# A state-space layer and a code-book feed-forward layer on one core: GpSimd fetches a quarter of the up rows in ten tiles instead of seven, with other pacing and a fourth buffer for down rows

## The chip, the cores and the metric

One core of one Trainium2 chip runs the kernel. The metric is the device time of one execution in microseconds (us). Before the change the median of three runs is 1306.84 us (1305.21 to 1307.73).

## What is computed

The input x has 2048 tokens of 512 values. A first part (`_L0_attn_ref`) projects it to 64 channels, runs four layers (layer norm, silu, a long convolution written as a recurrence, a 256-wide feed-forward) and projects back; the result is added to x and normalized. The second part, where the change is made, is a gated feed-forward whose weights are stored as indices into a code book of 8192 rows of 8 values:

```
Wg = codebook[idx_gate].reshape(1376, 512)
Wu = codebook[idx_up].reshape(1376, 512)
Wd = codebook[idx_down].reshape(512, 1376)
h = silu(x @ Wg.T) * (x @ Wu.T)
out = layernorm(x + h @ Wd.T)
```

## The kernel before

**Tiles.** The 1376 inner rows are cut into ten full tiles of 128 rows and one of 96. Each tile has two *units* of weights: unit 2k holds the gate rows and unit 2k+1 the up rows of tile k. A weight tile has 64 code-book entries for each of its rows.

**Rows picked by TensorE.** Most gate and up rows are not fetched by address but picked by matmul. The work is cut into *quads* of four entries for each of 128 rows. For a quad SP broadcasts the indices (`spread_parts`, line 301, into a ring of five `bc`), VectorE turns their low part into a one-hot (`one_hots`, four instructions), TensorE multiplies it with the code book in eight matmuls (`candidates`, line 710), and VectorE masks the result by the high part (`choose`). Each unit has four *rounds* (turns) of four quads (parts); `add_up` (line 729) sums a finished round with matmuls by `adder`, one 32-column strip for each part, into bank 3 or 4. After the last round ScalarE and VectorE copy the unit to a ring of four `w`.

**Rows fetched by GpSimd.** GpSimd fetches all down rows with indirect DMAs (`gather_down`, line 419): one gather brings one entry of 8 values for 128 rows, so that a tile of down rows takes 64 gathers (48 for the last). They land in a ring of three `stage_down`. In the up units of tiles 3 to 9 (`POOLED`) GpSimd also fetches the entries of the fourth part, 16 gathers to a unit (`gather_up`, line 404) into the single buffer `stage_up`; these units have four rounds of only three quads, and `turn_up` (line 746) turns the fetched rows into the fourth strip with four matmuls ahead of the last round's sum. There are 324 quads and 688 + 112 = 800 gathers.

**Order.** Everything is an order written out by hand, in which each engine waits on counters. Quads 0 to 7 are made in the set-up, and two quads in each of the 16 items of the first part (`quads_in`). From quad 40 on the ten stretches of `quads_of(k)` follow (29 quads in the first four, then 28): in stretch k TensorE puts tile k's gate and up products (`hidden`) and, in odd stretches, the down products of two tiles between the candidates, and at slot 3 or 4 it turns tile k's down rows (`turn_down`). The quads of stretch k are those of tile k+1 and part of the next. What stands below is called the tile stage.

**GpSimd's pacing.** The first three tiles of down rows and the first up unit are fetched in bursts of five or six gathers (`BURSTS`), each burst waiting until all before it have landed. From the fourth tile on `in_step` (line 393) ties gathers to quads: 1 to 3 gathers for a quad, after its candidates or after a round's sum. An up unit's gathers also wait until the up unit before it has been summed, since `stage_up` is one buffer, and a down tile's wait until the tile three before has been turned.

Of the kernel before, what the change touches and what calls it, by code (L numbers as in the profile page):

```python
# [25 lines left out]
def build(nc, a, out):  # L26
# [25 lines left out]
    def parts_in(unit):  # L52

        return 3 if unit in POOLED else 4

    ORDER = [(unit, n, part) for unit in range(2 * TILES) for n in range(ROUNDS) for part in range(parts_in(unit))]
# [10 lines left out]
    OVER = 8  # L67
    BCS = 5
    RING = 3
# [13 lines left out]
    TURN_LAST = 20  # L83
    FIRST_DOWN = 13
# [20 lines left out]
    def quads_in(t):  # L105

        return range(EARLY + 2 * t, EARLY + 2 * t + 2)
# [8 lines left out]
    def quads_of(k):  # L116

        first = AHEAD_QUADS
        for n in range(k + 1):
            most = min(ALL_QUADS, sum(unit < 2 * n + WRING for unit, _, _ in ORDER) + OVER)  # L120
            left = FULL - n
            count = min(most - first, -(-(ALL_QUADS - first) // left))
            if n == k:
                return range(first, first + count)
            first += count

    def gathers_at(quad):

        place = 3 if ends_round(quad) else ORDER[quad][2]
        for k in range(1, FULL - 1, 2):  # L130
            if quad in quads_of(k)[FIRST_DOWN:FIRST_DOWN + NT]:
                return AT_SUMS[place]
            if quad in quads_of(k):
                return AT_PAIR[place]
        return AT_QUAD[place]
# [4 lines left out]
    def round_of(quad):  # L140

        unit, n, _ = ORDER[quad]
        return ROUNDS * unit + n

    def ends_round(quad):

        unit, n, part = ORDER[quad]
        return part == parts_in(unit) - 1

    def ends_unit(quad):  # L150

        return 0 <= quad and ends_round(quad) and ORDER[quad][1] == ROUNDS - 1

    def sums_at(quad):

        return ends_round(quad - 2)
# [16 lines left out]
    with ctx:  # L173
# [15 lines left out]
        idx_down = sb("idx_down", [P, KT, INNER // CS], I32)  # L189
# [86 lines left out]
        def wd_of(k):  # L276
# [3 lines left out]
            first_index_in index_in index_down_in index_up_in idx_cleared first_split idx_split rows_in x_in0 x_in1 x_in2 x_in3 w_in bout_in book_in  # L280
# [6 lines left out]
            up_in down_in0 down_in1 down_in2 turned_down w_hi w_lo gate_made up_made gate_silu product act_hi_made act_lo_made  # L287
# [8 lines left out]
        def _(sp):  # L296
# [4 lines left out]
            def spread_parts(quad):  # L301

                unit, turn_n, part = ORDER[quad]
                n, slot = unit // 2, unit % 2 * UNIT + ROUNDS * part + turn_n
# [13 lines left out]

            sp.dma_start(raw[:, 0, 0:JG], ig[0:P, :]).then_inc(s["first_index_in"], 16)
            sp.dma_start(raw[:, 0, JG:JP], iu[0:P, :]).then_inc(s["first_index_in"], 16)  # L320
            sp.dma_start(idx_down[:, :, :], idn).then_inc(s["index_down_in"], 16)
# [22 lines left out]
            for n, unit in enumerate(POOLED):  # L344
                tile = unit // 2
                last_part = iu[tile * P:(tile + 1) * P, :].rearrange("p (q j) -> p q j", q=KT)[:, :, JD - ROUNDS:JD]
                sp.dma_start(idx_up[:, n, :].rearrange("p (q j) -> p q j", q=KT), last_part).then_inc(s["index_up_in"], 16)
# [7 lines left out]
            for quad in range(EARLY, ALL_QUADS):  # L355
                spread_parts(quad)
# [6 lines left out]
        def _(pool):  # L363
# [22 lines left out]
            pool.wait_ge(s["index_down_in"], 16)  # L386

            steps = [quad for quad in range(AHEAD_QUADS + FIRST_STEP, ALL_QUADS) for n in range(gathers_at(quad))]

            steps = iter(steps + KT * JD * [ALL_QUADS - 1])  # L390
            begun_at = [None]

            def in_step():


                quad = next(steps)
                if quad != begun_at[0]:
                    if sums_at(quad):
                        pool.wait_ge(s["summed"], round_of(quad - 2) + 1)
                    else:  # L400
                        pool.wait_ge(s["candidates"], quad + 1)
                begun_at[0] = quad

            def gather_up(n):
                if n == 0:
                    pool.wait_ge(s["index_up_in"], 16 * len(POOLED))
                else:

                    pool.wait_ge(s["summed"], ROUNDS * (list(POOLED)[n - 1] + 1))
                for j in range(JD):  # L410
                    if n:
                        in_step()
                    elif j and j in BURSTS:
                        pool.wait_ge(s["up_in"], 16 * j)
                    pool.indirect_dma_start(stage_up[:, j * CS:(j + 1) * CS], None, a["L0_ffn_codebook"],  # L415
                                            bass.IndirectOffsetOnAxis(ap=idx_up[:, n, j:j + 1], axis=0)
                                            ).then_inc(s["up_in"], 16)

            def gather_down(k, q):
                columns = JD if k < FULL else REST // CS  # L420
                begun = q * columns
                for j in range(columns):
                    if k >= RING:
# [1031 lines left out]
```

## Time and profile before

| | |
|---|---|
| median of 3 runs | 1306.84 us |
| the profiled execution | 1303.51 us |
| its span in the trace | 1301.5 us |
| mean granted TensorE clock | 0.981 of full speed |
| TensorE busy | 95% of the span |
| VectorE busy | 81% |
| ScalarE busy | 20% |
| GpSimd busy | 65%, 815 instructions |

Busy time is the union of an engine's instructions over the span. DMA-issuing instructions of SP and ScalarE are not counted as busy, but GpSimd's gathers are, since GpSimd itself prepares them; the time until the data has landed is longer than the instruction. In the slices of the span one digit is a fortieth of it, 32.5 us, and gives the busy share in tenths. In the rows of groups the second number after the bar is the mean duration of one instruction in ns, and what stands after the second bar is the idle time ahead of the group's instructions, with what ended it.

### The profile page before, as it was taken

How to read it: one execution, taken by the hardware profiler on the slowest of the kernel's cores; microseconds unless marked ns; L12 is line 12 of the kernel's file. 1: busy time of each engine (PE TensorE's matmuls, PEld its weight loads, DVE VectorE, ACT ScalarE, POOL GpSimd, SP SyncE). 2: the span in 40 equal slices, each digit the busy share in tenths (PEclk: the TensorE clock that was granted, in tenths of full speed). 3: DMA queues.
4: the chain of work that ended last, by engine and by line, in shares of the span. 5: the costliest groups of instructions: out<-in, count | busy, mean ns of one | idle time of the engine just before them, and what ended most of it. 6: DMA issues, size and time to landing. Idle time of an engine off the chain costs nothing.

```text
span 1301.5 us, 16670 instructions
## 1 busy us (share of the span) xinstructions
PE 1241.4 (95%) x5467; PEld 864.9 (66%) x5467; DVE 1052.6 (81%) x2290; ACT 262.4 (20%) x395; POOL 850.0 (65%) x815
## 2 busy tenths in 40 slices
PE   6868999979999999999999999999999999999998
PEld 4534444436777777777777777776777776778876
DVE  3998999868988778878778878777878777879845
ACT  2325676674000000000000000000000000000025
POOL 3566656666677777777766777566777666777700
PEclk8978999989999999999999999999999999999999
DMA  9322222201334323343323433323333323334303
GB/s 216 55 68 52 59 51 52 51 3 36 97 94 93 68 69 87 90 92 83 71 59 84 92 87 83 73 61 76 92 89 84 71 60 78 90 76 87 67 1 130
DMA packets 97291, 98.54 MB, mean 76 GB/s; under 512 B 50797, under 2 KB 55669, under 8 KB 97206
## 3 DMA queue, kind: packets, MB, share of 16 engines
q1 hardware_dynamic: 67572, 89.16, 23.6%
q0 software_dynamic: 25600, 3.33, 7.7%
q10 hardware_dynamic: 4034, 4.98, 1.3%
q8 instruction: 45, 0.74, 0.2%
q14 instruction: 40, 0.33, 0.1%
HBM read 92.50 MB, written 4.90 MB: 75 GB/s over the span
## 4 chain that ended last, share of the span: by engine, by line
PE 87%; DVE 8%; issue 2%; ACT 1%; SPq 1%; DMA 1%; DVEq 0%; ACTq 0%
PE cand L684 46%; PE bank L684 40%; DVE one_hot L1076 3%; DVE work L1060 1%; DMA book_in<-in_L_ffn_codebook 1%; DVE small L1060 1%; DVE chosen L1094 1%; PE cand L860 1%; SPq L325 0%; ACT x L537 0%; PE bank L951 0%; DVE x L1060 0%; DVE tab L1060 0%; ACT x1t_hi L541 0%; DVE work L1321 0%
## 5 line engine op out<-in xcount | busy, mean ns | idle before, releaser
L428 POOL DMA_INDIRECT stage_down<-in_L_ffn_codebook,idx_down x688 | 726.9, 1057 | 335.9 <-issue 185.3
L684 PE MATMUL cand<-one_hot,book 128*128 128x512 f32 (+1 forms) x2592 | 665.7, 399 | 17.1 <-DVE one_hot L1076 17.1
L1076 DVE TENSOR_SCALAR one_hot<-bc,low_of 128x512 fp32r<-128x512 uint16 (+1 forms) x1296 | 545.3, 482 | 116.7 <-PE cand L684 114.6
L684 PEld LDWEIGHTS cand<-one_hot,book 128*128 128x128 f32 x2592 | 477.8, 189 | 206.4 <-issue 61.8
L1094 DVE SCALAR_TENSOR_TENSOR chosen<-bc,high_of,cand 128x512 f32<-128x512 uint16 (+1 forms) x324 | 235.1, 726 | 10.8 <-PE bank L684 7.5
L684 PE MATMUL bank<-x1t_hi,w 128*128 128x512 f32 (+1 forms) x704 | 242.0, 399 | 0.0
L415 POOL DMA_INDIRECT stage_up<-in_L_ffn_codebook,idx_up x112 | 121.0, 1080 | 51.0 <-issue 30.4
L684 PEld LDWEIGHTS bank<-x1t_hi,w 128*128 128x128 f32 (+1 forms) x704 | 130.2, 185 | 33.2 <-issue 2.1
L684 PE MATMUL bank<-x1t_lo,w 128*128 128x512 f32 (+1 forms) x352 | 138.8, 394 | 0.0
L630 ACT ACTIVATE prod<-bank 128x512 f32<-128x512 f32 (+1 forms) x44 | 26.3, 598 | 390.7 <-PE bank L684 390.7
L637 ACT ACTIVATE act_hi<-prod 128x512 fp32r<-128x512 f32 x40 | 25.3, 632 | 335.4 <-DVE prod L1060 335.4
L684 PE MATMUL bank<-chosen,adder 128*32 128x512 f32 (+1 forms) x648 | 91.9, 594 | 0.0
L684 PE MATMUL bank<-wd,act_hi 128*128 128x512 f32 x272 | 85.1, 394 | 1.6 <-DVE x L1060 1.6
L1060 DVE TENSOR_TENSOR x<-x,bank 128x512 f32<-128x512 f32 x76 | 51.7, 681 | 31.8 <-PE bank L684 31.8
L684 PEld LDWEIGHTS bank<-x1t_lo,w 128*128 128x128 f32 (+1 forms) x352 | 65.2, 185 | 16.7 <-issue 1.4
L684 PEld LDWEIGHTS bank<-wd,act_hi 128*128 128x128 f32 x272 | 50.9, 188 | 14.2 <-DVE x L1060 2.4
L684 PE MATMUL bank<-wd,act_lo 128*128 128x512 f32 x136 | 53.6, 394 | 0.0
L1060 DVE TENSOR_TENSOR prod<-prod,bank 128x512 f32<-128x512 f32 (+1 forms) x44 | 29.9, 679 | 22.7 <-PE bank L684 22.7
L491 ACT ACTIVATE w<-bank 128x512 fp32r<-128x512 f32 (+1 forms) x22 | 12.9, 588 | 148.7 <-PE bank L684 148.6
L684 PE MATMUL bank<-work,w2t 128*128 128x512 f32 x64 | 34.8, 670 | 5.4 <-issue 5.4
L684 PE MATMUL bank<-work,mean_p 64*128 64x512 f32 x72 | 30.1, 693 | 8.6 <-issue 7.8
L684 PEld LDWEIGHTS bank<-chosen,adder 128*32 128x32 f32 x648 | 13.7, 108 | 29.7 <-issue 25.6
(179 smaller groups left out, 755.6 us busy)
## 6 DMA issues: line engine op xcount, KB each, us to landing
bc<-index_parts SPq DMA_DIRECT2D x292, 256.0 KB, 3.2
stage_down<-in_L_ffn_codebook,idx_down POOLq DMA_INDIRECT x688, 2.8
bc<-index_parts_rest SPq DMA_DIRECT2D x32, 192.0 KB, 3.2
x<-in_L_attn_x ACTq DMA_DIRECT2D x4, 1024.0 KB, 10.8
out_x<-x SPq DMA_DIRECT2D x16, 256.0 KB, 2.0
stage_up<-in_L_ffn_codebook,idx_up POOLq DMA_INDIRECT x112
index_parts<-parts_t SPq DMA_DIRECT2D x20, 32.0 KB, 1.9
w_in<-in_L_attn_W ACTq DMA_DIRECT2D x2, 256.0 KB, 8.4
```

Source lines behind the costliest of these rows:

```text
L415: pool.indirect_dma_start(stage_up[:, j * CS:(j + 1) * CS], None, a["L0_ffn_codebook"], bass.IndirectOffsetOnAxis(ap=idx_up[:, n, j:j + 1] ...
L428: pool.indirect_dma_start(stage_down[k % RING][:, q, j * CS:(j + 1) * CS], None, a["L0_ffn_codebook"], bass.IndirectOffsetOnAxis(ap=idx_do ...
L491: act.activation(w[unit % WRING][:, 0, :, 0:nw], bank[3 + unit % 2][:, 0:KT * nw].rearrange("p (q n) -> p q n", q=KT), ACT.Copy).then_inc( ...
L630: act.activation(prod[0:n, c % 2, :], bank[0][0:n, :], ACT.Silu).then_inc(s["gate_silu"], 1)
L637: act.activation(act_of(k)[0][0:n, c * C:(c + 1) * C], prod[0:n, c % 2, :], ACT.Copy).then_inc(s["act_hi_made"], 1)
L684: return pe.matmul(dst, lhs, rhs, start=start, stop=stop)
L860: done = pe.transpose(turned_x1[tile % 2][:, k * P:(k + 1) * P], x[:, tile, k * P:(k + 1) * P], ident[:, :])
L1060: return v.tensor_tensor(o, x0, x1, op)
L1076: done = v.tensor_scalar(one_hot[quad % 2][:, q, 0:nw], bc[quad % BCS][:, 0:nw], low_of[:, q:q + 1], None, ALU.is_equal)
L1094: v.scalar_tensor_tensor(chosen[quad % CHOSEN][:, 0:nw], bc[quad % BCS][:, nw:2 * nw], high_of[:, 0:1], cand[cand_of(quad)][:, 0:nw], ALU. ...
```

## The change

- `POOLED` now holds the up units of all ten full tiles. What GpSimd fetches of a unit is no longer one part in each round but one whole turn (16 entries for 128 rows, still 16 gathers): a pooled unit has three rounds of four quads. There are 312 quads and 688 + 160 = 848 gathers.
- `turn_up` puts the 16 fetched entries into the first eight rows of each of the four strips: 16 matmuls of 8 columns instead of four of 32, ahead of the last of the three sums.
- GpSimd's order is a list, `GATHERS`. The bursts' waits are gone. Up unit 1 (U1, the second) now stands ahead of down tiles 1 to 3, and like all later ones it waits until the up unit before it has been summed.
- `in_step` lets two or three gathers begin at each quad's candidates, from the ninth quad of the tile stage on.
- A fourth `stage_down`; `idx_down` becomes a ring of five tiles that SP refills (`refill`, one small DMA in each of six stretches).
- The up indices are kept by two VectorE copies (`keep_up`) instead of seven SP loads.
- The items of the first part take three quads in two items instead of four; the tile stage begins at quad 32 and has 28 quads in each of its ten stretches.

```diff
-    ROUNDS = 4
-    POOLED = {2 * k + 1: ahead for k, ahead in zip(
-        range(3, FULL), ((3, 0), (5, 3), (6, 2), (7, 1), (8, 0), (8, 3), (9, 2)))}
-    ORDER = [(unit, n, part) for unit in range(2 * TILES) for n in range(ROUNDS) for part in range(parts_in(unit))]
+    TURNS, PARTS = 4, 4
+    POOLED = [2 * k + 1 for k in range(FULL)]
+    GATHERS = "U0 D0 U1 D1 D2 D3 U2 D4 U3 D5 U4 D6 U5 D7 U6 D8 U7 D9 U8 D10 U9".split()
+    def turns_of(unit):
+        return range(1, TURNS) if unit in POOLED else range(TURNS)
+    ORDER = [(unit, turn, part) for unit in range(2 * TILES) for turn in turns_of(unit) for part in range(PARTS)]
...
-    RING = 3
+    RING = 4
+    IRING = RING + 1
...
-    BURSTS = (0, 6, 11)
-    AT_QUAD, AT_PAIR, AT_SUMS = (1, 2, 2, 3), (2, 2, 2, 3), (3, 2, 3, 3)
-    FIRST_STEP = 13
-    AHEAD_QUADS = EARLY + 2 * ITEMS
+    AHEAD_QUADS = EARLY + 3 * ITEMS // 2
+    REFILL = 12
+    AT_QUAD = (2, 3, 2, 3)
+    FIRST_STEP = 8
...
-        return range(EARLY + 2 * t, EARLY + 2 * t + 2)
+        first = EARLY + 3 * (t // 2) + 2 * (t % 2)
+        return range(first, first + 2 - t % 2)
...
+            begins = [quad for quad in range(AHEAD_QUADS + FIRST_STEP, ALL_QUADS) for n in range(AT_QUAD[quad % PARTS])]
+            paced = [0]
             def in_step():
+                quad = begins[paced[0]]
+                if paced[0] == 0 or begins[paced[0] - 1] != quad:
+                    pool.wait_ge(s["candidates"], quad + 1)
+                paced[0] += 1
+
+            def gather_up(k):
+                pool.wait_ge(s["index_up_kept"], 1 if k == 0 else 2)
+                if k:
+                    pool.wait_ge(s["summed"], rounds_through(POOLED[k - 1]))
+                for j in range(JD):
+                    if k > 1:
+                        in_step()
+                    pool.indirect_dma_start(stage_up[:, j * CS:(j + 1) * CS], None, a["L0_ffn_codebook"],
+                                            bass.IndirectOffsetOnAxis(ap=idx_up[:, k, j:j + 1], axis=0)
+                                            ).then_inc(s["up_in"], 16)
+
+            def gather_down(k):
+                pool.wait_ge(s["index_down_in"], 16 * (1 + max(0, k - RING)))
+                if k >= RING:
+                    pool.wait_ge(s["turned_down"], k - RING + 1)
...
             def turn_up(unit):
-                pe.wait_ge(s["up_in"], 16 * JD * (list(POOLED).index(unit) + 1))
+                pe.wait_ge(s["up_in"], 16 * JD * (POOLED.index(unit) + 1))
                 for q in range(KT):
-                    mm(bank[3 + unit % 2][P - SUB:P, q * P:(q + 1) * P], stage_up[:, q * SUB:(q + 1) * SUB], ident[:, :])
+                    for part in range(PARTS):
+                        column = (PARTS * q + part) * CS
+                        mm(bank[3 + unit % 2][part * SUB:part * SUB + CS, q * P:(q + 1) * P], stage_up[:, column:column + CS], ident[:, :],
+                           False, False)
```

The order on GpSimd's queue before, from its last set-up instruction on; an `x64` on a `stage_down` row is one tile of down rows, an `x16` on a `stage_up` row one up unit:

```order
L384 AFFINE_SELECT adder<-adder 128x8
L428 DMA stage_down<-in_L_ffn_codebook,idx_down 128x8 x192
L415 DMA stage_up<-in_L_ffn_codebook,idx_up 128x8 x16
L428 DMA stage_down<-in_L_ffn_codebook,idx_down 128x8 x176
L415 DMA stage_up<-in_L_ffn_codebook,idx_up 128x8 x16
L428 DMA stage_down<-in_L_ffn_codebook,idx_down 128x8 x48
L415 DMA stage_up<-in_L_ffn_codebook,idx_up 128x8 x16
```

The same place now:

```order
L374 AFFINE_SELECT adder<-adder 128x8
L395 DMA stage_up<-in_L_ffn_codebook,idx_up 128x8 x16
L408 DMA stage_down<-in_L_ffn_codebook,idx_down 128x8 x64
L395 DMA stage_up<-in_L_ffn_codebook,idx_up 128x8 x16
L408 DMA stage_down<-in_L_ffn_codebook,idx_down 128x8 x192
L395 DMA stage_up<-in_L_ffn_codebook,idx_up 128x8 x16
L408 DMA stage_down<-in_L_ffn_codebook,idx_down 128x8 x64
L395 DMA stage_up<-in_L_ffn_codebook,idx_up 128x8 x16
```

Three tiles of down rows stood ahead of the first up unit, and none of them waited for TensorE. Now one tile stands there; the other three stand behind the second up unit and with it behind its wait for the first one's sums. Later on an up unit comes with every 64 down gathers.

TensorE's queue at the end of an up unit in an odd stretch of the tile stage, before:

```order
L684 MATMUL cand<-one_hot,book 128x512 x8
L684 MATMUL bank<-wd,act_hi 128x512 x2
L684 MATMUL bank<-wd,act_lo 128x512
L684 MATMUL bank<-wd,act_hi 128x512 x2
L684 MATMUL bank<-wd,act_lo 128x512
L684 MATMUL bank<-ident,stage_up 32x128 x4
L684 MATMUL bank<-chosen,adder 32x512 x3
L684 MATMUL cand<-one_hot,book 128x512 x8
```

and now:

```order
L659 MATMUL cand<-one_hot,book 128x512 x8
L659 MATMUL bank<-wd,act_hi 128x512 x2
L659 MATMUL bank<-wd,act_lo 128x512
L659 MATMUL bank<-wd,act_hi 128x512 x2
L659 MATMUL bank<-wd,act_lo 128x512
L659 MATMUL bank<-ident,stage_up 8x128 x16
L659 MATMUL bank<-chosen,adder 32x512 x4
L659 MATMUL cand<-one_hot,book 128x512 x8
```

The `stage_up` matmuls, which wait for the unit's 16 gathers, are 16 instead of four, stand ahead of a sum of four strips instead of three, and occur ten times instead of seven. All later candidates stand behind them.

## Rows read from the trace of the kernel before

**Rows 1.** The page: TensorE and GpSimd busy, and GpSimd by slices.
```profile
PE 1241.4 (95%) x5467; PEld 864.9 (66%) x5467; DVE 1052.6 (81%) x2290; ACT 262.4 (20%) x395; POOL 850.0 (65%) x815
...
POOL 3566656666677777777766777566777666777700
```

**Rows 2.** Groups of instructions: the down gathers.
```profile
L428 POOL DMA_INDIRECT stage_down<-in_L_ffn_codebook,idx_down x688 | 726.9, 1057 | 335.9 <-issue 185.3
```

**Rows 3.** Timeline of GpSimd, idle VectorE: start, length, instruction, idle before.
```profile
257.78 0.95 POOL L428 DMA_INDIRECT stage_down<-in_L_ffn_codebook,idx_down  x1 [0.30 <-issue]
259.03 0.94 POOL L428 DMA_INDIRECT stage_down<-in_L_ffn_codebook,idx_down  x1 [0.30 <-issue]
```

**Rows 4.** Stretches: GpSimd busy (gathers), TensorE clock, DMA share, GB/s.
```profile
90.00:252.00 162.00, 103.59 (x94) 0.97 0.23 54
420.00:520.00 100.00, 77.75 (x74) 1.00 0.32 75
520.00:620.00 100.00, 78.06 (x73) 1.00 0.39 88
```

**Rows 5.** DMA issues: the median time from a down gather's issue to landing.
```profile
stage_down<-in_L_ffn_codebook,idx_down POOLq DMA_INDIRECT x688, 2.8
```

**Rows 6.** One tile's instructions: the up gathers, first and last start.
```profile
L415 POOL DMA_INDIRECT stage_up<-in_L_ffn_codebook,idx_up x112: 938/1008/2245, 340.0 to 1127.6; - x112
```

**Rows 7.** Timeline of VectorE in an item of the first part.
```profile
139.43 1.67 DVE L1076 TENSOR_SCALAR one_hot<-bc,low_of 128x512 fp32r<-128x512 uint16 x4
141.02 0.68 DVE L1060 TENSOR_TENSOR work<-h,work 128x512 f32<-128x512 f32 x1
...
146.01 0.73 DVE L1094 SCALAR_TENSOR_TENSOR chosen<-bc,high_of,cand 128x512 f32<-128x512 uint16 x1
146.67 0.68 DVE L1060 TENSOR_TENSOR w<-bank,w 128x512 fp32r<-128x512 f32 x1
```

**Rows 8.** Timeline of TensorE: item 14 begins, quad 40's candidates, quad 94's sum.
```profile
228.63 0.28 PE L684 MATMUL bank<-work,turn 128*128 128x1 f32 x2
...
307.47 2.10 PE L684 MATMUL cand<-one_hot,book 128*128 128x512 f32 x8
...
486.81 2.03 PE L684 MATMUL cand<-one_hot,book 128*128 128x512 f32 x8
```

**Rows 9.** Timeline of TensorE: pooled units 7 (whole), 9, 11, 13, 17, 19.
```profile
580.29 0.73 PE L684 MATMUL bank<-ident,stage_up 128*32 128x128 f32 x5
...
581.75 2.11 PE L684 MATMUL cand<-one_hot,book 128*128 128x512 f32 x8
...
687.10 0.73 PE L684 MATMUL bank<-ident,stage_up 128*32 128x128 f32 x5
...
773.24 0.73 PE L684 MATMUL bank<-ident,stage_up 128*32 128x128 f32 x5
...
879.68 0.73 PE L684 MATMUL bank<-ident,stage_up 128*32 128x128 f32 x5
...
1074.51 0.73 PE L684 MATMUL bank<-ident,stage_up 128*32 128x128 f32 x5
...
1161.96 0.73 PE L684 MATMUL bank<-ident,stage_up 128*32 128x128 f32 x5
```

**Rows 10.** Timeline of TensorE: a plain round's sum, and the candidates behind it.
```profile
482.47 1.07 PE L684 MATMUL bank<-chosen,adder 128*32 128x512 f32 x8
483.47 2.12 PE L684 MATMUL cand<-one_hot,book 128*128 128x512 f32 x8
```

**Rows 11.** Timeline of TensorE: the same four matmuls ahead of and behind an idle time.
```profile
262.77 1.98 PE L684 MATMUL bank<-work,w2t 128*128 128x512 f32 x4
...
271.82 1.11 PE L860 MATMUL cand<-ident,x 128*128 128x128 f32 x4 [3.12 <-ACT x L537]
...
274.87 3.54 PE L684 MATMUL bank<-work,w2t 128*128 128x512 f32 x4
```

**Rows 12.** Waits: GpSimd's down gathers, on landings of earlier gathers.
```profile
POOL stage_down L428 <- DMA stage_down<-in_L_ffn_codebook,idx_down: 77.3, 35, 7.5
```

More of the change, by code:

```diff
@@ L116, in quads_of @@
     def quads_of(k):
[L118 to L135, printed above, removed]
+        per_tile = (ALL_QUADS - AHEAD_QUADS) // FULL
+        return range(AHEAD_QUADS + per_tile * k, AHEAD_QUADS + per_tile * (k + 1))
     def unit_of(quad):
@@ L140, in round_of, with rounds_through @@
     def round_of(quad):
-        unit, n, _ = ORDER[quad]
-        return ROUNDS * unit + n
+        return quad // PARTS
+    def rounds_through(unit):
+        return sum(len(turns_of(u)) for u in range(unit + 1))
     def ends_round(quad):
-        unit, n, part = ORDER[quad]
-        return part == parts_in(unit) - 1
+        return quad % PARTS == PARTS - 1
     def ends_unit(quad):
-        return 0 <= quad and ends_round(quad) and ORDER[quad][1] == ROUNDS - 1
-    def sums_at(quad):
-        return ends_round(quad - 2)
+        return 0 <= quad and ends_round(quad) and ORDER[quad][1] == TURNS - 1
     def rows_in(unit):
@@ L301, in spread_parts @@
             def spread_parts(quad):
-                unit, turn_n, part = ORDER[quad]
-                n, slot = unit // 2, unit % 2 * UNIT + ROUNDS * part + turn_n
+                unit, turn, part = ORDER[quad]
+                n, slot = unit // 2, unit % 2 * UNIT + TURNS * part + turn
                 nw = width(quad)
@@ L355, in _ @@
             for quad in range(EARLY, ALL_QUADS):
+                for k in range(IRING, TILES):
+                    if quad == quads_of(k - IRING)[REFILL]:
+                        refill(k)
                 spread_parts(quad)
@@ L393, in in_step @@
             def in_step():
[L396 to L406, printed above, removed]
-                else:
[L409 to L417, printed above, removed]
@@ L486, in keep_picked @@
                 nw = rows_in(unit)
-                act.wait_ge(s["summed"], ROUNDS * (unit + 1))
+                act.wait_ge(s["summed"], rounds_through(unit))
                 if unit >= WRING:
@@ L917, in _ @@
             for t in range(ITEMS):
-                quad, second = quads_in(t)
+                quads = quads_in(t)
                 if t % NC:
@@ L931, in _ @@
                     back(t - 3)
-                candidates(quad)
+                candidates(quads[0])
                 if t >= 2:
                     spread(t - 2)
-                candidates(second)
-                add_up(quad - 1)
-                add_up(second - 1)
+                for quad in quads[1:]:
+                    candidates(quad)
+                for quad in quads:
+                    add_up(quad - 1)
             def turn_down(k, n):
@@ L1295, in _ @@
                 l, c = divmod(t, NC)
-                quad, second = quads_in(t)
+                quads = quads_in(t)
                 if c:
@@ L1301, in _ @@
                     add_mixed(t - 1)
-                one_hots(quad + 1)
+                one_hots(quads[0] + 1)
                 v.wait_ge(s["rs1_made"], t + 1)
@@ L1326, in _ @@
                 tt(d, g, tab[:, l, :], ALU.mult).then_inc(s["damped"], 1)
-                choose(quad)
-                one_hots(second + 1)
-                choose(second)
+                choose(quads[0])
+                for quad in quads[1:]:
+                    one_hots(quad + 1)
+                    choose(quad)
             for b in range(2):
```

81 lines of the change are left out of this document (36 added, 45 removed).

## The prediction

> **What bounds the kernel now.** I began with the page: TensorE is busy 95% of the span, so it seems the only bound, and GpSimd with 65% seems to have room [rows 1]. The second reading is wrong, and the prediction hangs on it. The 65% count only the gathers' own durations, 1.06 us each [rows 2]. The timeline of GpSimd shows what a gather takes of its queue: from one start to the next 1.25 us where nothing is waited for and VectorE is idle, 0.94 to 0.95 us of instruction and 0.30 us ahead of it [rows 3]. In the stretches of the tile stage where GpSimd never waits, 74 and 73 gathers fit into 100 us, so 1.35 and 1.37 us each; in the first part the mean duration is 103.59 / 94 = 1.10 us, with the 0.30 us 1.40 [rows 4]. So 800 gathers take about 800 x 1.36 = 1088 us of queue. They have to be begun in time: the last up gather of before begins at 1127.6 [rows 6] and TensorE turns it at 1161.96 [rows 9]. TensorE bounds the kernel only because GpSimd starts at the beginning and is some 30 us early at the end.
>
> **The change, part by part** (times on the span of the profiled execution, 1301.5 us).
>
> *First part: 8 quads fewer.* VectorE is packed there. A quad costs it 1.59 us of one-hots (139.43 to 141.02) and 0.66 us of mask (146.01 to 146.67), 2.25 us [rows 7]. Bounds for the 8: 18 us if VectorE sets every item, nothing if the idle times that TensorE gets bring its clock from 2.4 to 1.2 GHz: behind one of 3.12 us four matmuls took 3.54 instead of 1.98 us [rows 11]. I take 2.0 us a quad, near VectorE's rate, since VectorE was the packed engine: 16 us off. Quad 40's place in the program, 307.47 [rows 8], is reached at 291.5.
>
> *GpSimd's 105 us of idleness.* U0 and D0 are 80 gathers, done at about 9 + 80 x 1.3 = 113 us (1.3 lies between the 1.25 and 1.40 above; nothing hangs on it). Then the queue stops: U1 waits until unit 1 is summed, and D1 to D3 stand behind it. Unit 1 ends with quad 27, which is summed when item 13 ends. Item 14 begins at 228.63 [rows 8]; seven of the shortened items are over by then, so 228.6 - 7 x 2.0 + 2 (sum and turning) = 217. Of before's cost for this I count nothing as regained: the bursts' waits of 77.3 us [rows 12] lay in the time that is now idle anyway, up to 217, or between there and the tile stage, and go by the sum below.
>
> *The first late up unit.* From 217 on U1, D1, D2, D3, U2 are 16 + 192 + 16 = 224 gathers. To the end of the items (at 252 in before, where the first of rows 4 ends; now 252 - 16 = 236) 19 / 1.40 = 14 of them; to 291.5, with VectorE mostly idle, 55.5 / 1.25 = 44. In the tile stage they take 1.37 us. TensorE wants U2 at the end of unit 5, at slot 25 of the second stretch, 54 quads into the tile stage. At that slot TensorE stood in before just ahead of 486.81 [rows 8]; now 486.8 - 16 + 1 (for turning U1) = 472. Until then another 180.5 / 1.37 = 132 gathers; 34 are left. With TensorE stopped VectorE stops too, so they take 1.25 us: 42 us. The last one lands 2.8 us after its issue [rows 5]; that makes 516. **TensorE stands still for 44 us**, and every later candidate is queued behind that wait.
>
> *From U2 to U8, six intervals.* Each has 64 down and 16 up gathers, 80 x 1.37 = 110 us. TensorE's own interval between pooled units was in turn 106.8, 86.1 and 106.4 us, and 194.8 us for units 13 to 17, so about 87 or 106.5 [rows 9], long where most of the down products lie. It loses one sum of a round in the short ones (1.0 us [rows 10]); turning costs more. Turning four matmuls added 1.46 - 1.00 = 0.46 us [rows 9, 10]; the 16 narrower ones lie between the same 0.46 us (four strips side by side) and four times that, 1.8 us. I take 1.0, and -0.5 us for an interval in all. A standstill brings the clock down for a while: 3.54 against 1.98 us for four matmuls and 1.11 us for the transposes ahead [rows 11]; I put 3 us on every interval. So TensorE has 90 or 109 us of work. In a short interval GpSimd does 90 / 1.37 = 66 gathers beside it and 14 at 1.25 alone: 108 us. In a long one 109.5 us. Three of each: 652.5 us. U8 lands at 516 + 652.5 = 1168.5. As a test, 704 gathers from 217 on: (1168.5 - 217 - 1.5) / 704 = 1.35 us each.
>
> *The rest.* Behind the turning of unit 17 before had 1301.5 - 1074.5 = 227 us [rows 9]. Now 227 + 3 - 0.5 = 229.5: U9 comes 64 gathers later (88 us, TensorE needs 90), with no new wait. The end is at 1398.
>
> *Edits at nothing.* The two copies of up indices are 0.5 us of VectorE at most, in the set-up. The refills of `idx_down` go through SP's queue behind loads made five quads ahead, and wait for down tiles that landed a stretch before; if that cover were gone, the broadcasts behind them would be late. The fourth down buffer removes a wait that GpSimd, being late, would never come to. The pacing by quads has the same fate: the ninth quad's permission is given long before U2's first gather, and U9's permissions reach to quad 264, near where TensorE then is.
>
> **The sum**: -16 (first part), +44 (U2), then GpSimd's intervals in place of TensorE's, 652.5 against 1074.5 - 486.8 = 588, so +64.5, +1 turning U1, +2.5 behind unit 17: 1301.5 + 96 = 1397.5, the 1398 above but for rounding. The profiled execution took 2.0 us more than its span and is 3.3 us below the median of the three runs, so I expect a median of **1403 us**, 7.4% slower.
>
> **A rule against the rows.** The Trainium skill (DMA: Bandwidth & Descriptors, Anatomy of one DMA) puts nearly all of a GpSimd DMA's fixed 2 us down to completion and says that many descriptors can be emitted before their generation costs something. By it 48 gathers more would cost the queue next to nothing; here rows 3 show 1.25 us for each even without a wait. The skill's GPSIMD Engine Reference (Key points) says that GpSimd shares its SBUF interfaces with some VectorE instructions; rows 3 and 4 agree in that the spacing is 1.25 us beside an idle VectorE and 1.35 to 1.40 beside a busy one.
>
> **Rivals.**
> 1. *GpSimd keeps up, and the kernel is faster.* The queue would have to issue denser than rows 3 show, once no burst waits cut it. Place: U2 to U8. It decides at the spacing with which 704 gathers fit between 217 and the time at which TensorE would want U8 unhindered, 472 + 3 x 86.5 + 3 x 106 = 1050: (1050 - 217) / 704 = 1.18 us. Price: -16 us in the first part and 588 - 578 = 10 us in the intervals, so 1301.5 - 26 + 1 = 1276.5, as a median 1282. For it: the 0.30 us ahead of each gather carries no named cause. Against it: it stands there in runs of gathers that wait for nothing. The skill's rule above would lead here. Chance 0.04.
> 2. *GpSimd is the bound, but at its floor.* If what stretches gathers beside VectorE vanished with new timing, 704 x 1.25 = 880: U8 at 1098.5, the end at 1328, a median of 1333. Against it: the one-hots are as many for a quad as before, and the rows are from stretches just like the new ones. Chance 0.03.
> 3. *The second up unit doesn't hold the queue.* If U1's wait were met early (the change would not do there what its order says), GpSimd would go on at 113: U2 at 422, no standstill, and U8 at 422 + 480 x 1.37 = 1080, 30 us behind TensorE. The end: 1311, a median of 1316. The count waited for is seven rounds, reached with quad 27, so chance 0.02. It shows that most of the loss hangs on the idle 105 us, and a third on 80 gathers for a stretch of 28 quads.
>
> **How the numbers follow.** My forecast has 0.91. Its own range: with 1.33 us for each of the 704 gathers U8 lands at 1155 and the median is 1389.5; with 1.40, the first part's spacing, at 1204 and 1439; a first part that saves 8 us less moves both the start and the end by about 8, and the turning's bounds move little, since GpSimd is the bound. Cases beyond 1434 and below 1380 within the forecast I put at 0.08 together, the rivals at 0.09. So 1380 to 1434 holds the rest. Over 0.2%, about what a measurement of this kernel can tell, on the faster side lies rival 1 alone: 0.04; no change 0.01, for a spacing just above 1.18; slower 0.95.
>
> **What would show it.** Right: GpSimd idle from about 113 to 217, then gathers without a gap to about 1260; TensorE waiting for landings of `stage_up` for about 44 us near 472, and for 10 to 20 us in every second stretch; some 108 us between the turnings of pooled units, alternation gone; a digit 9 or 8 in GpSimd's slices; a lower granted clock at the standstills. Wrong: a spacing below 1.2 us, turnings 87 and 106 us apart, or waits on the chain that name one-hots or `stage_down`.

## The result, and the profile after

The changed kernel takes 1404.18 us, the median of four runs (1402.97 to 1406.09), against 1306.71 before (also four runs, 1305.21 to 1307.73): a ratio of 1.0748 (95% interval 1.0730 to 1.0767). It is 97.5 us slower; 1403 was predicted.

| | before | after |
|---|---|---|
| the profiled execution | 1303.51 us | 1404.62 us |
| its span | 1301.5 us | 1402.8 us |
| mean granted TensorE clock | 0.981 | 0.942 |

The page of the kernel after, the lines that answer to [rows 1, 2]:

```profile
PE 1221.2 (87%) x5611; PEld 856.2 (61%) x5611; DVE 1027.3 (73%) x2232; ACT 262.5 (19%) x395; POOL 891.3 (64%) x863
...
PE   6869999799999509949999967999985998999998
...
POOL 6772004777777777777777777777777777770000
...
L408 POOL DMA_INDIRECT stage_down<-in_L_ffn_codebook,idx_down x688 | 729.4, 1060 | 209.6 <-issue 201.4
```

TensorE has 20 us less to do and the program lasts 101 us longer. GpSimd's slices hold two zeros near the start, and from there a 7 almost to the end: with 0.3 us of issue ahead of every gather, a 7 is a GpSimd that never rests. Its share of busy time even fell, from 65% to 64%. TensorE has four holes (50, 4, 67 and 85 in its slices), the standstills of 49, 20, 18 and 20 us that come below. The view of waits of the kernel after (engine, line, what was waited for: us in total, times, the longest) names the standstills of TensorE and of GpSimd:

```profile
PE bank L659 <- DMA stage_up<-in_L_ffn_codebook,idx_up: 114.9, 8, 49.0
POOL stage_up L395 <- PE bank L659: 104.9, 1, 104.9
```

GpSimd's own is seen in its timeline of the kernel after:

```profile
117.40 0.94 POOL L408 DMA_INDIRECT stage_down<-in_L_ffn_codebook,idx_down  x1 [0.30 <-issue]
223.20 0.94 POOL L395 DMA_INDIRECT stage_up<-in_L_ffn_codebook,idx_up  x1 [104.86 <-PE bank L659]
```

GpSimd has done its 80th gather at 118.3 and stands until TensorE has summed unit 1. The timeline of TensorE of the kernel after has that sum, and the turnings of U0 and of U2 to U8:

```profile
220.48 1.06 PE L659 MATMUL bank<-ident,stage_up 128*8 128x128 f32 x32
221.35 1.04 PE L659 MATMUL bank<-chosen,adder 128*32 128x512 f32 x8
222.32 0.38 PE L659 MATMUL bank<-work,turn 128*128 128x1 f32 x2
...
522.91 1.90 PE L659 MATMUL bank<-ident,stage_up 128*8 128x128 f32 x32 [49.03 <-DMA stage_up<-in_L_ffn_codebook,idx_up]
524.57 1.88 PE L659 MATMUL bank<-chosen,adder 128*32 128x512 f32 x8
526.38 2.13 PE L659 MATMUL cand<-one_hot,book 128*128 128x512 f32 x8
...
632.42 1.89 PE L659 MATMUL bank<-ident,stage_up 128*8 128x128 f32 x32 [20.42 <-DMA stage_up<-in_L_ffn_codebook,idx_up]
...
741.42 1.90 PE L659 MATMUL bank<-ident,stage_up 128*8 128x128 f32 x32 [2.17 <-DMA stage_up<-in_L_ffn_codebook,idx_up]
...
848.55 1.89 PE L659 MATMUL bank<-ident,stage_up 128*8 128x128 f32 x32 [18.08 <-DMA stage_up<-in_L_ffn_codebook,idx_up]
...
958.21 1.06 PE L659 MATMUL bank<-ident,stage_up 128*8 128x128 f32 x32 [1.90 <-DMA stage_up<-in_L_ffn_codebook,idx_up]
...
1066.03 1.89 PE L659 MATMUL bank<-ident,stage_up 128*8 128x128 f32 x32 [20.38 <-DMA stage_up<-in_L_ffn_codebook,idx_up]
...
1175.15 1.06 PE L659 MATMUL bank<-ident,stage_up 128*8 128x128 f32 x32 [2.27 <-DMA stage_up<-in_L_ffn_codebook,idx_up]
```

Every up unit from U2 on is late. From turning to turning it is 109.5, 109.0, 107.1, 109.7, 107.8 and 109.1 us, where before 87 and 106.5 alternated [rows 9]: TensorE has taken GpSimd's beat. An interval that was short before now ends with 18 to 20 us of standstill, a long one with 2.

The stretches of the kernel after (length, then busy us and instructions of PE, PEld, DVE, ACT and POOL, granted clock, DMA share, GB/s) give the price of a gather, as [rows 3, 4] did:

```profile
252.00:296.00 44.00, 36.09 (x130) 18.05 (x128) 34.55 (x82) 32.00 (x58) 33.34 (x36) 0.92 0.09 4
300.00:470.00 170.00, 169.34 (x799) 125.07 (x799) 142.74 (x294) 12.03 (x20) 132.49 (x124) 1.00 0.36 83
476.00:520.00 44.00, 0.00 (x0) 0.00 (x0) 0.00 (x0) 0.00 (x0) 33.34 (x36) 0.53 0.08 4
523.00:1175.00 652.00, 581.32 (x2760) 427.54 (x2759) 468.34 (x954) 40.35 (x66) 505.73 (x481) 0.95 0.33 72
```

In the tile stage, beside working engines, a gather takes 170 / 124 = 1.37 us of the queue; in the standstill, with every other engine idle, 44 / 36 = 1.22; over the six intervals, which hold both, 652 / 481 = 1.355. But between 252 and 296 us, ahead of the tile stage, it takes 1.22 us too, with VectorE busy for 79% of the time: a busy VectorE is not enough to make a gather slow (more on it below). In the standstill the granted clock is 0.53, the level of 1.2 GHz.

### The profile page after: what moved, and what is told of

The parts are those of the page before. It is cut to its first block, busy times and chain, and to the rows that moved or that the text cites. A ratio compares the mean times of both kernels' runs of the same rounds, so it can differ in the third digit from the quotient of the medians.

```text
span 1402.8 us, 16907 instructions
## 1 busy us (share of the span) xinstructions
PE 1221.2 (87%) x5611; PEld 856.2 (61%) x5611; DVE 1027.3 (73%) x2232; ACT 262.5 (19%) x395; POOL 891.3 (64%) x863
## 4 chain that ended last, share of the span: by engine, by line
PE 49%; POOL 30%; issue 10%; DVE 6%; DMA 3%; SPq 1%; ACT 1%; DVEq 0%; POOLq 0%; ACTq 0%
PE cand L659 26%; PE bank L659 23%; POOL stage_down L408 21%; POOL stage_up L395 9%; DVE one_hot L1060 2%; DMA stage_up<-in_L_ffn_codebook,idx_up 2%; DVE work L1039 1%; DMA book_in<-in_L_ffn_codebook 1%; DVE work L1307 1%; DVE chosen L1078 1%; SPq L316 0%; ACT work L558 0%; DVE small L1039 0%; DMA bc<-index_parts 0%; PE bank L930 0%
## 5 line engine op out<-in xcount | busy, mean ns | idle before, releaser
L659 PE MATMUL cand<-one_hot,book 128*128 128x512 f32 (+1 forms) x2496 | 643.4, 400 | 18.4 <-DVE one_hot L1060 18.4
L1060 DVE TENSOR_SCALAR one_hot<-bc,low_of 128x512 fp32r<-128x512 uint16 (+1 forms) x1248 | 523.8, 481 | 101.1 <-PE cand L659 99.6
L659 PEld LDWEIGHTS cand<-one_hot,book 128*128 128x128 f32 x2496 | 463.6, 190 | 196.8 <-issue 57.2
L1078 DVE SCALAR_TENSOR_TENSOR chosen<-bc,high_of,cand 128x512 f32<-128x512 uint16 (+1 forms) x312 | 226.2, 725 | 145.1 <-PE bank L659 141.0
L395 POOL DMA_INDIRECT stage_up<-in_L_ffn_codebook,idx_up x160 | 159.8, 999 | 158.5 <-PE bank L659 104.9
L659 PE MATMUL bank<-ident,stage_up 128*8 128x128 f32 x320 | 14.8, 344 | 114.9 <-DMA stage_up<-in_L_ffn_codebook,idx_up 114.9
L659 PE MATMUL bank<-chosen,adder 128*32 128x512 f32 (+1 forms) x624 | 85.1, 618 | 0.6 <-DVE chosen L1078 0.6
L659 PEld LDWEIGHTS bank<-ident,stage_up 128*8 128x8 f32 x320 | 9.6, 107 | 120.7 <-issue 119.2
```

The costliest lines, as they stand in the source:

```text
L659: return pe.matmul(dst, lhs, rhs, start=start, stop=stop)
L1060: done = v.tensor_scalar(one_hot[quad % 2][:, q, 0:nw], bc[quad % BCS][:, 0:nw], low_of[:, q:q + 1], None, ALU.is_equal)
L1078: v.scalar_tensor_tensor(chosen[quad % CHOSEN][:, 0:nw], bc[quad % BCS][:, nw:2 * nw], high_of[:, 0:1], cand[cand_of(quad)][:, 0:nw], ALU. ...
```

## The experiments

The theory is that of the prediction: GpSimd's queue is the bound, by two things together, the stop at U1 and 80 gathers for a stretch of 28 quads. The rivals that these rows leave are that one of the two would do it alone, and that something else in the change (the 16 narrow matmuls, the new sums, the refills) costs as well. Two kernels leave something out: in `e2_fewer_gathers` and `e3_both` the fourth quarter of the down rows of tiles 4 to 10 isn't fetched, and the products are formed with what lies in the buffer; all instructions of the other engines remain. The first four ran beside the kernel before at 1304.89 us (median of seven runs), the other four beside it at 1305.83 (25 runs).

**e1: the stop taken away by order alone.**

```diff
-    GATHERS = "U0 D0 U1 D1 D2 D3 U2 D4 U3 ...".split()
+    GATHERS = "U0 D0 D1 D2 U1 D3 U2 D4 U3 ...".split()
```

> The changed kernel with D1 and D2 moved ahead of the second up unit (U0 D0 D1 D2 U1 D3 U2 ...), so that GpSimd's queue isn't held by the wait for unit 1's sums; nothing else differs. Theory (GpSimd's queue is the bound, 1.355 us a gather): no idle time of GpSimd near 118 to 222; U2 is fetched at about 8.7 + 304 x 1.355 = 421, 50 us ahead of TensorE's place at 474; U3 to U6 are in time, U7 comes at 963 against 946 and U8 at 1072 against 1068, so two small standstills of about 17 and 4 us; the end is 1072 + 228 = 1300, a median of 1302 to 1306, like the kernel before. Rival (the loss comes from the work itself: 16 narrow matmuls, more gathers beside VectorE, the first part): moving the gathers changes little, above 1370.

Measured: 1313.11 us (1312.24 to 1315.01), 1.0075 of before (1.0056 to 1.0093). The edit gives back 91 us (1404.2 - 1313.1) of the 97.5, and GpSimd's idle time is gone, so the stop at U1 is the larger part of the cause. But I was 7 us low. The turnings of U5, U7 and U8 in TensorE's timeline of e1:

```profile
756.47 1.06 PE L659 MATMUL bank<-ident,stage_up 128*8 128x128 f32 x32 [0.61 <-DMA stage_up<-in_L_ffn_codebook,idx_up]
...
973.19 1.90 PE L659 MATMUL bank<-ident,stage_up 128*8 128x128 f32 x32 [19.28 <-DMA stage_up<-in_L_ffn_codebook,idx_up]
1082.61 1.06 PE L659 MATMUL bank<-ident,stage_up 128*8 128x128 f32 x32 [1.93 <-DMA stage_up<-in_L_ffn_codebook,idx_up]
```

GpSimd falls behind by degrees, is overtaken at U5 and costs TensorE 25.6 us in five waits. U8 was expected at 1072 and came at 1082.6. I had used 1.355 us a gather, the mean of the six intervals of the changed kernel. The timeline of GpSimd of e1, whose first gather begins at 8.48, has the last gathers of U2, U5 and U8:

```profile
426.14 0.94 POOL L395 DMA_INDIRECT stage_up<-in_L_ffn_codebook,idx_up  x1 [0.30 <-issue]
...
753.58 1.15 POOL L395 DMA_INDIRECT stage_up<-in_L_ffn_codebook,idx_up  x1 [0.30 <-issue]
...
1078.55 0.94 POOL L395 DMA_INDIRECT stage_up<-in_L_ffn_codebook,idx_up  x1 [0.30 <-issue]
```

Over all 784 gathers it is (1079.5 - 8.5) / 784 = 1.366 us, which makes 8.6 us of the 10; most of the rest is the landing of the last one, which I had left out. The first 304 took 1.377 us each, the 240 up to U5, beside a TensorE that waits 0.6 us, 1.364, and the 240 up to U8, with standstills, 1.354. So the mean was too low in two ways: it held standstills, and it left out all that lies ahead of U2, which makes 6.7 us. Why the gathers are dearest there isn't shown.

**e2: the stop kept, the surplus of gathers taken away.** A stretch then has 64 gathers, 88 us of the queue, where TensorE needs 87 to 106.

```diff
-                for q in range(KT):
+                for q in range(KT if k < RING else KT - 1):
                     for j in range(JD if k < FULL else REST // CS):
```

(and the three waits on landings count accordingly).

> The changed kernel without the last 16 of the 64 down gathers of each tile from the fifth on (12 of 48 in the last): the fourth quarter of those down rows is left out, and what an earlier tile left in the buffer is used in its place. The stop at U1 stays. Theory: the standstill at U2 stays at 49 us, since D1 to D3 are whole; from then on 64 gathers take 87 us, less than TensorE's own 87 to 106 us, so the turnings of pooled units are 87 and 106 us apart in turn again, with waits of 0 to 3 us; U8 at 523 + 578 = 1101, the end at 1329, a median of 1328 to 1334. Rival (TensorE and VectorE are slowed by something else in each stretch): still near 108 us for each interval, about 1400.

Measured: 1332.46 us (1330.99 to 1334.12), 1.0218 (1.0199 to 1.0238), as expected. In the timeline of TensorE of e2 one standstill is left:

```profile
524.57 1.68 PE L663 MATMUL bank<-ident,stage_up 128*8 128x128 f32 x28 [47.89 <-DMA stage_up<-in_L_ffn_codebook,idx_up]
613.54 1.06 PE L663 MATMUL bank<-ident,stage_up 128*8 128x128 f32 x32
718.72 1.06 PE L663 MATMUL bank<-ident,stage_up 128*8 128x128 f32 x32
```

Behind it the intervals are TensorE's own again, 89 and 105 us (87.4 and 105.2 in turn from there on). So the beat of 109 us was that of 80 gathers, and nothing in the turning or the sums.

**e3: both.**

> Both edits: D1 and D2 ahead of U1, and 48 instead of 64 down gathers for each tile from the fifth on (the fourth quarter of those down rows is left out). Theory: GpSimd bounds nothing any more, TensorE's own time shows: U2 turned at 474 and U8 at 474 + 578 = 1052, the end at 1279, a median of 1278 to 1285, some 25 us faster than the kernel before; no wait for stage_up over 3 us. Rival (the rest of the change isn't faster by itself): 1300 or more.

Measured: 1282.35 us (1278.37 to 1283.34), 0.9827 (0.9802 to 0.9851), as expected. The timeline of TensorE of e3:

```profile
475.93 1.06 PE L663 MATMUL bank<-ident,stage_up 128*8 128x128 f32 x32
563.31 1.06 PE L663 MATMUL bank<-ident,stage_up 128*8 128x128 f32 x32
668.45 1.06 PE L663 MATMUL bank<-ident,stage_up 128*8 128x128 f32 x32
...
1053.52 1.06 PE L663 MATMUL bank<-ident,stage_up 128*8 128x128 f32 x32
```

No turning waits. This is what the change is worth to TensorE and VectorE if GpSimd costs nothing: 22.5 us. It refutes the rival that another part of the change costs more than it saves. One might object that e3 has fewer gathers, and that gathers slow the other engines down. The stretches of e3 from U2 to U4 and from U6 to U8 answer it:

```profile
475.90:668.40 192.50, 190.72 (x921) 141.42 (x920) 155.88 (x319) 13.46 (x22) 149.52 (x142) 1.00 0.35 81
...
861.00:1053.50 192.50, 190.73 (x921) 141.41 (x920) 156.01 (x319) 13.46 (x22) 124.38 (x116) 1.00 0.34 80
```

In the first GpSimd never rests and begins 142 gathers, in the second it waits at times and begins 116; TensorE and VectorE are as busy in both, and the turnings as far apart, 192.5 us. As long as nobody waits for them, gathers cost the other engines nothing here.

The four kernels form a square: from e3 the surplus alone costs 31 us (e1), the stop alone 50 (e2), both together 122. The 41 us that are missing from the sum of the parts are GpSimd's lead. The timeline of GpSimd of e3 has the last gather of U2:

```profile
428.74 0.94 POOL L399 DMA_INDIRECT stage_up<-in_L_ffn_codebook,idx_up  x1 [0.30 <-issue]
```

With 2.8 us for the landing it is some 44 us ahead of TensorE's turning at 475.9. U2 to U8 is 577.6 us of TensorE's own time (475.93 to 1053.52) and 652.2 of GpSimd's, so the surplus is 74.6 us; less the lead that leaves 31. The stop puts U2's last gather at 522.0 in e2, 93 us later; less the lead that leaves 49. Either alone uses the lead up, and there is only one: both together cost 74.6 + 49 = 124.

**e4: the bursts' waits of U0 and D0 put back**, to find why the set-up had become 3 us longer (below).

```diff
+                    elif k == 0 and j in (6, 11):
+                        pool.wait_ge(s["up_in"], 16 * j)
```

(and the same for D0's landings.)

> The changed kernel with the waits of before's bursts put back for U0 and D0 only (five or six gathers, then wait until all have landed). Those gathers still end ahead of unit 1's sums. Theory on the step that I missed (the set-up takes 3 us longer because gathers without pauses compete with its loads: the book's landing ends VectorE's wait 1.3 us later and the columns' 0.9 us later): the first scan of the first part moves back from 95.1 to about 92 to 93, unit 1's sum from 222 to about 220, and all that hangs on it, so the end is 2 to 3 us earlier, a median of 1401 to 1402.5. Rival (the copies of the up indices and code order cost it): the first scan stays at 95, 1404.

Measured: 1404.23 us (1401.29 to 1409.99), the median of the changed kernel, so no gain can be told. In its profiled execution VectorE's first scan of the first part is at 92.7 instead of 95.1 us, but e1, e2 and e3, which have no such waits, have it at 93.2 to 93.9, though up to there their instructions are those of the changed kernel. Inconclusive: the difference that e4 was to show is about as large as that between one execution and another.

**e5: the kernel before without the bursts' waits**, since 77.3 us of waiting [rows 12] went with the change, and might have been worth something or protected something.

```diff
-                    elif j in BURSTS and begun + j:
-                        pool.wait_ge(s[f"down_in{k}"], 16 * (begun + j))
```

(with the two like it.)

> The kernel before without the waits of its bursts (the first three down tiles and the first up unit are gathered without a pause); everything else as before. Theory: GpSimd's queue isn't the bound there, so being earlier by the bursts' waits wins nothing: 1303 to 1308, with the set-up 1 to 3 us later where gathers compete with the set-up's loads, as in the changed kernel. Rival (the burst waits cost the kernel before something that the change then saved): 1295 or less.

Measured: 1307.11 us (1300.95 to 1311.18, ten runs), 1.0012 (0.9989 to 1.0035): no difference. The view of waits shows where the waiting went, first before, then in e5:

```profile
POOL stage_down L428 <- PE bank L684: 59.8, 36, 4.3
...
POOL stage_down L424 <- PE bank L678: 139.3, 48, 58.1
```

The 77.3 us have moved: GpSimd gets to its later waits on TensorE sooner, and waits there 79.5 us longer. Costing the bursts at nothing was right.

**e8: the stop put into the kernel before**, which has 64 or 80 gathers to a stretch and so some room.

```diff
                         pool.wait_ge(s["turned_down"], k - RING + 1)
+                    if q == 0 and k == 1:
+                        pool.wait_ge(s["summed"], 2 * ROUNDS)
```

> The kernel before with the change's stop alone: GpSimd's second down tile waits until unit 1 has been summed; gathers, quads and all else as before. Theory, by the same arithmetic: GpSimd is idle from about 114 to 218; the two down tiles and the first up unit in bursts then end at about 450 (needed at 580); 192 gathers without a pause to the up unit of tile 4 end at 713, but TensorE is there at 687: a standstill of some 26 us; from then on a cycle is 64 gathers, 88 us, shorter than TensorE's 97, so nothing more is lost beyond 0 to 3 us. A median of 1325 to 1340. Rival 1 (the stop costs nothing with fewer gathers): 1303 to 1308. Rival 2 (the stop by itself costs what the changed kernel lost, about its 105 us of idleness): 1390 or more.

Measured: 1338.67 us (1335.21 to 1341.56), 1.0264 (1.0221 to 1.0306), as expected. The timeline of TensorE of e8 has one standstill, at the second pooled unit:

```profile
716.85 1.25 PE L686 MATMUL bank<-ident,stage_up 128*32 128x128 f32 x5 [27.39 <-DMA stage_up<-in_L_ffn_codebook,idx_up]
```

GpSimd idles 94 us there (126 to 220), and only 27 to 33 of them reach the end: the rest is the lead that the kernel before has. It shows the stop acting alone, in the other kernel.

**e6: a version with fewer gathers.** Eight pooled units, none of them in tiles 0 and 5, so that U1 has nobody to wait for and there are 816 gathers; two quads in every item of the first part.

```diff
-    POOLED = [2 * k + 1 for k in range(FULL)]
-    GATHERS = "U0 D0 U1 D1 D2 D3 U2 D4 U3 D5 U4 D6 U5 D7 ...".split()
+    POOLED = [2 * k + 1 for k in (1, 2, 3, 4, 6, 7, 8, 9)]
+    GATHERS = "D0 D1 U1 D2 D3 U2 D4 U3 D5 U4 D6 D7 U6 D8 ...".split()
...
-    AHEAD_QUADS = EARLY + 3 * ITEMS // 2
+    AHEAD_QUADS = EARLY + 2 * ITEMS
...
-    AT_QUAD = (2, 3, 2, 3)
+    AT_QUAD = (3, 3, 3, 3)
```

> The changed kernel's turn-wise up gathers in eight tiles (1 to 4 and 6 to 9), two quads in each item as before, 28 quads in each stretch, no gather held by unit 1 (order D0 D1 U1 D2 D3 U2 D4 U3 D5 U4 D6 D7 U6 ...), 816 gathers. Theory: at 1.37 us a gather every up unit is in time by 14 us or more, so TensorE bounds it; against before 4 quads (4 x 1.87 us) and 8 sums (1.0 us) less, turning +4 us, set-up +3 us: 1295 to 1299. Rival (one turn by GpSimd is no better than one part): 1303 to 1308.

Measured: 1294.40 us (1291.32 to 1297.53), 0.9914 (0.9885 to 0.9942). TensorE waits for no up unit. It beats both kernels, the one before by 11 us, and lies 0.6 us below the range that was expected.

**e7: nine pooled units**, all but tile 4's, with e1's order and 832 gathers.

```diff
-    POOLED = [2 * k + 1 for k in range(FULL)]
-    GATHERS = "U0 D0 U1 D1 D2 D3 U2 D4 U3 D5 U4 D6 U5 D7 ...".split()
+    POOLED = [2 * k + 1 for k in (0, 1, 2, 3, 5, 6, 7, 8, 9)]
+    GATHERS = "U0 D0 D1 D2 U1 D3 U2 D4 U3 D5 D6 U5 D7 ...".split()
...
-    AT_QUAD = (2, 3, 2, 3)
+    AT_QUAD = (3, 3, 3, 3)
```

(and stretches of 28 or 29 quads.)

> The changed kernel without tile 4's up gathers (nine tiles, 832 gathers, 28 or 29 quads in a stretch) and with the order U0 D0 D1 D2 U1 D3 U2 D4 U3 D5 D6 U5 ...; the first part stays as in the changed kernel. Theory: against the run with 48 down gathers a tile (TensorE's own time, 1282 us) it has 4 quads and one sum more, 7.6 us; GpSimd ends each up unit 5 to 30 us ahead, at 1.366 us a gather: 1287 to 1293, a version faster than both kernels. Rival (nine tiles are already too many for the queue): a standstill of 5 to 15 us in the second half, 1295 to 1305.

Measured: 1302.00 us (1297.69 to 1304.24, twelve runs), 0.9977 (0.9959 to 0.9996). A miss of 9 us or more: the rival that stood in its expectation, nine tiles are too many for the queue, holds. The timeline of TensorE of e7:

```profile
957.57 1.76 PE L659 MATMUL bank<-ident,stage_up 128*8 128x128 f32 x32 [2.83 <-DMA stage_up<-in_L_ffn_codebook,idx_up]
...
1156.50 1.89 PE L659 MATMUL bank<-ident,stage_up 128*8 128x128 f32 x32 [4.69 <-DMA stage_up<-in_L_ffn_codebook,idx_up]
```

The waits for `stage_up` are 9.7 us in all. I had planned with the 1.366 us of e1; the 832 gathers of e7, from 8.76 to 1155.0, took 1.378 each, 10 us more in all. Why they are slower than e1's isn't shown.

## Why the prediction was right, step by step

**What bounds the kernel.** GpSimd is the bound from 223 us on, at 64% "busy". Right, and shown by e1 to e3. The step that carries the prediction is the one from busy time to queue time, 1.06 to 1.37 us a gather. One of its own signs forgot that step: it wanted an 8 or 9 in GpSimd's slices. A queue that never rests shows 1.06 / 1.37 = 0.77 there, and the slices have the 7.

**What stretches a gather.** The prediction says 1.25 us beside an idle VectorE and 1.35 to 1.40 beside a busy one. The prices are right, the condition is not. Beside the two gathers of [rows 3] VectorE was at work, as its timeline of the kernel before shows:

```profile
257.88 0.75 DVE L1284 SCALAR_TENSOR_TENSOR h<-bank,cols,h 128x512 f32<-128x512 f32 x1 [2.42 <-PE bank L684]
258.73 0.69 DVE L1060 TENSOR_TENSOR x<-x,cand 128x512 f32<-128x512 f32 x1
```

What tells slow gathers from fast ones in the tile stage is the one-hots. The timelines of GpSimd and of VectorE of the kernel after:

```profile
339.90 1.19 POOL L408 DMA_INDIRECT stage_down<-in_L_ffn_codebook,idx_down  x1 [0.30 <-issue]
341.39 0.95 POOL L408 DMA_INDIRECT stage_down<-in_L_ffn_codebook,idx_down  x1 [0.30 <-issue]
...
339.69 1.67 DVE L1060 TENSOR_SCALAR one_hot<-bc,low_of 128x512 fp32r<-128x512 uint16 x4 [1.10 <-PE cand L659]
341.28 0.74 DVE L1078 SCALAR_TENSOR_TENSOR chosen<-bc,high_of,cand 128x512 f32<-128x512 uint16 x1
341.94 0.68 DVE L1039 TENSOR_TENSOR w<-bank,w 128x512 fp32r<-128x512 f32 x1
```

Between 300 and 470 us, 33 of the 124 gathers have no one-hot beside them, though 29 of these have another instruction of VectorE: all 33 take 0.94 or 0.95 us. The 91 that a one-hot overlaps take 1.12 on average, up to 2.34 (26 of them no more than 0.96), and that alone makes 1.37 of 0.94 + 0.30. From 527 to 1175 it is the same, 189 gathers at 0.94 to 0.96 against 290 at 1.12 on average. So a quad costs GpSimd time too. (The counts are mine, from start and length in the two timelines.) In the first part other instructions stretch gathers as well (up to 1.55 us between 223 and 252, with no one-hot beside), and which isn't shown. The sums of the prediction stand, since its stretches without quads have 1.22 to 1.25 and those with quads 1.37.

**The stop.** Foretold from 113 to 217 us, found from 118.3 to 223.2. Right in length (104.9 against 104), but both ends are late, for two reasons. It ends 6 us late because the first part does. It begins 5 us late because the 80 gathers of U0 and D0 (8.67 to 118.34) took 1.37 us each, not the 1.3 taken. As nothing hangs on the beginning, that error has no price here.

**The first part is the step that failed.** It was to give 16 us, 2.0 for a quad. Quad 32's candidates, in quad 40's place, came at 296.5 instead of 307.5: 11 us. VectorE's scans, the recurrences of the layers, divide it into three terms. Up to the first scan the set-up is 3.2 us longer (95.10 against 91.91), where I had put 0.5 us; from the first to the last scan it is 145.3 instead of 155.4 us, so 10.1 us for seven or eight quads, 1.3 to 1.4 each; behind the last scan it is 4.1 us fewer, some of which may be the granted clock, 0.94 instead of 0.91 between 240 and 300 us. Why the quad is worth less than VectorE's rate is in the timeline of VectorE of the kernel after, in an item with one quad:

```profile
166.46 0.69 DVE L1039 TENSOR_TENSOR h<-h,bank 128x512 f32<-128x512 f32 x1 [0.56 <-PE bank L659]
...
171.02 0.69 DVE L1039 TENSOR_TENSOR work<-work,tab 128x512 f32<-128x512 f32 x1 [0.37 <-ACT work L558]
```

It waits, briefly, for TensorE and for ScalarE. The timeline of ScalarE at the same place:

```profile
165.65 0.63 ACT L477 ACTIVATE work<-h 128x512 f32<-128x512 f32 x1
166.29 1.28 ACT L565 ACT_TABLE_LOAD   x1
167.59 1.27 ACT L434 ACTIVATE work<-bank,eps 128x512 f32<-128x512 f32 x2
168.88 1.28 ACT L558 ACT_TABLE_LOAD   x1
170.17 0.81 ACT L558 ACTIVATE work<-work,cols 128x512 f32<-128x512 f32 x1
```

It runs without a gap here, 2.56 of these 5.3 us in table loads, and VectorE's 0.37 us are for its last result. With one quad VectorE isn't the only packed engine of an item. That ScalarE is the next limit is read from these rows; no run took the loads away. What made the set-up longer stays open too. e4 did not settle it, and the first scan of all kernels without the early bursts lies between 92.5 and 95.1, so that part of the 3.2 us may be nothing but the difference between executions.

**U2 and the standstill.** 224 gathers from 217 on were to end in a turning at 516; from 223.2 on they ended in one at 522.9, after 299.7 us instead of 299. TensorE was at its place at 473.9 instead of 472. So 49 us in place of 44: 6.2 from the late start, 0.7 from the gathers, less the 1.9 by which TensorE came later itself.

**Six intervals.** 652.5 us foretold, 652.2 found; the three short ones are 108.1 us on average and the long ones 109.3, against 108 and 109.5. The three terms within were less exact. The turning with its 16 matmuls is 0.87 us (220.48 to 221.35) at full speed, a little under the 1.0 taken, within the bounds of 0.46 and 1.8. The standstill's clock was put at 3 us an interval. After the longest one the turning took 1.66 us and the sum 1.81, 0.8 us each above the 0.87 and 0.97 at full speed, and the candidates behind them 1.97, as ever: 1.7 us. Ahead of 848.55 TensorE stood for 18 us only, yet there the candidates were slowed as well, and it is 2.5 us. Neither could matter to the intervals, as GpSimd set them.

**The rest.** 229.5 us behind U8's turning foretold, 227.65 found; the 3 us for the clock were not lost there, U8's turning itself (1.06) ran at full speed.

**The sum.** The span is 4.8 us over the 1398: +6.9 at U2, -0.3 in the intervals, -1.9 behind U8. The median came within 1.2 us because a second error went the other way: I had added 5.3 us from the profiled execution's distance to the median, and this time the profiled execution lies 0.4 us above it, so that from span to median it is 1.4. A part of the closeness is luck, then. The mechanism and the terms are not.

**The rules of the Trainium skill.** What the Trainium skill (DMA: Bandwidth & Descriptors, Anatomy of one DMA) says of descriptors that cost little to emit does not carry over to these gathers: 1.22 us of the queue each in the standstill, with nothing else at work. Rival 1, to which it would lead, needed 1.18, and beside the one-hots it was 1.37. The Trainium skill (GPSIMD Engine Reference, Key points) has GpSimd contend with some VectorE instructions only, for SBUF interfaces that the two share. The trace agrees in that some instructions, the one-hots, stretch a gather, 1.12 us against 0.94, and others, the masks, don't; that it is by these interfaces is not shown. The Trainium skill counts instructions with two SBUF inputs among those that contend, and here the one with `prod` and `act_hi` left all 14 gathers beside it, without a one-hot, at 0.94 to 0.95 us.

**The rivals.** Rival 3, no stop at U1, was costed at 1316; e1, which has that but for its order, took 1313. Rival 2, the floor of 1.25 in the tile stage, is refuted by the 1.37 between 300 and 470 us.

## What to carry to other kernels

Count a queue by the distance of its starts, not by its busy time, and set that, times the instructions between two points which another engine needs, against that engine's own interval; where the two lie within a few per cent, as in e1 and e7, take the distance from stretches with the same work on the other engines, because an average that holds standstills, or leaves a packed stretch out, flatters it. A fill of a single buffer stops all that is queued behind it until the buffer's last use: before moving one forward, look at what stands behind it, since here the same gathers in another order were worth 91 us.

## What was not expected of the hardware

The low clock behind a standstill is short. [Rows 11] had led me to 3 us; after 49 us of idleness, with 0.53 granted in it, only the 3.5 us of turning and sum (522.91 to 526.38) ran at the 1.2 GHz level. It isn't the same each time: after 18 us of idleness (848.55) the candidates behind the sum were slowed too, 2.79 us instead of 1.97. The length of the wait doesn't tell whether the clock falls: the turning behind 2.17 us of waiting (741.42) took 1.90 us, at a granted clock of 0.50, and the one behind 2.27 (1175.15) took 1.06, at 1.00. Sixteen matmuls of 8 columns take 0.87 us, less than twice the 0.46 of four of 32 columns. And the granted clock in one and the same stretch, 240 to 300 us, differs from execution to execution, 0.94 in the kernel after and 0.83 in e2, which has the same instructions there; that makes passages of a few microseconds there poor evidence.
